# Turning q and k ahead of the products with values, and copying them ahead of the outputs

### Which function is being tuned?

```python
def _layer(x, wqkv, qs, ksc, wo, lg, lb, w1, b1, w2, b2):
    h = shift_token(x)
    q, k, v = jnp.split(h @ wqkv, 3, axis=-1)          # 8 heads of 64
    q, k, v = (to_heads(q), to_heads(k), to_heads(v))
    q = l2norm(q) * qs
    k = l2norm(k) * ksc
    q, k = rotary_xpos(q, k)
    o = local_attention(q, k, v)    # windows of 64, each sees itself and the one before
    x = x + merge_heads(o) @ wo
    h = layernorm(shift_token(x)) * lg + lb
    a, g = jnp.split(h @ w1 + b1, 2, axis=-1)
    return x + (a * gelu(g)) @ w2 + b2

x = x + 0.5 * local_layers(layernorm(x))
x = x + global_attention(layernorm(x))
x = x + 0.5 * local_layers(layernorm(x))
```

### What was edited?

In each slot TensorE now turns q and k before the products with values, and ScalarE copies q and k before the outputs. In slots 0, 2 and 3 the copy of the outputs also moves behind the copy of q and k; in slot 1, where q and k are copied ahead of the inverse norms, it moves behind both. JOBS follows the new order, so that q, k and the outputs use other banks of the four than before.

```diff
-        JOBS = [("v", 0), ("o2", 0), ("qkt", 0), ("qkt", 1), ("g", 0), ("g", 1), ("pt", 0), ("pt", 1), ("g", 2),
-                ("v", 1), ("o2", 1), ("qkt", 2), ("qkt", 3), ("a", 0), ("a", 1), ("pt", 2), ("pt", 3), ("a", 2),
-                ("v", 2), ("o2", 2), ("qkt", 4), ("qkt", 5), ("w2", 0), ("pt", 4), ("pt", 5), ("wo", 0),
-                ("v", 3), ("o2", 3), ("qkt", 6), ("qkt", 7), ("mean", 0), ("pt", 6), ("pt", 7), ("var", 0), None, None]
+        JOBS = [("v", 0), ("qkt", 0), ("qkt", 1), ("o2", 0), ("g", 0), ("g", 1), ("pt", 0), ("pt", 1), ("g", 2),
+                ("v", 1), ("qkt", 2), ("qkt", 3), ("o2", 1), ("a", 0), ("a", 1), ("pt", 2), ("pt", 3), ("a", 2),
+                ("v", 2), ("qkt", 4), ("qkt", 5), ("o2", 2), ("w2", 0), ("pt", 4), ("pt", 5), ("wo", 0),
+                ("v", 3), ("qkt", 6), ("qkt", 7), ("o2", 3), ("mean", 0), ("pt", 6), ("pt", 7), ("var", 0), None, None]
...
                     if tile0 is not None:
                         project_qk(s)
                         project_v(s)
+                    turn_qk(s)
                     weigh_values(s)
-                    turn_qk(s)
...
                     squares(s)
                     if s != 1:
                         keep_values(s)
-                    keep_outputs(s)
                     if s == 1:
                         keep_qk(s)
                     inverse_norms(s)
                     if s != 1:
                         keep_qk(s)
+                    keep_outputs(s)
                     if s == 0:
                         gelu(0)
```

### What did one profiled run look like?

The page is one execution under the profiler, slowest core; times in us unless marked ns, Lnnn a source line. Parts: engine busy times, 40 slices in busy tenths (PEclk is TensorE's granted clock), DMA queues, the critical chain, the costliest instruction groups (busy, mean ns, idle before and its releaser), DMA issues. The chain is left out here.

```text
span 2507.3 us, 52491 instructions
## 1 busy us (share of the span) xinstructions
PE 2192.4 (87%) x17232; PEld 1134.3 (45%) x17232; DVE 1786.3 (71%) x2855; ACT 1494.4 (60%) x3102; POOL 982.4 (39%) x844
## 2 busy tenths in 40 slices
PE   4799999999998767999999999866999999999986
PEld 2455555555554233444444444323555555555553
DVE  3677777777776367777777777536777777787772
ACT  4567767767767323555555555525667667677663
POOL 0666657666665020000000000005766666666660
PEclk9899999999999877999999999969999999999997
DMA  3011011110101021111111111000111011110011
GB/s 93 20 25 22 21 25 37 30 31 21 25 21 22 29 81 54 34 34 34 34 35 34 34 35 35 18 28 18 24 22 24 21 41 27 31 25 21 21 24 38
DMA packets 58213, 78.17 MB, mean 31 GB/s; under 512 B 9684, under 2 KB 28968, under 8 KB 58120
## 3 DMA queue, kind: packets, MB, share of 16 engines
q1 hardware_dynamic: 58120, 76.95, 11.8%
HBM read 34.06 MB, written 8.39 MB: 17 GB/s over the span
## 5 line engine op out<-in xcount | busy, mean ns | idle before, releaser
L1145 DVE TENSOR_REDUCE nm<-psr 128x1 f32<-128x512 f32 (+3 forms) x768 | 415.6, 555 | 156.4 <-PE psr L772 127.7
L1461 POOL TENSOR_TENSOR pr<-pr,psum_e 128x512 f32<-128x512 f32 x256 | 261.5, 1043 | 434.9 <-DVE psum_e L932 434.9
L1474 POOL TENSOR_TENSOR t<-qkn,rope_n 128x512 f32<-128x512 f32 x256 | 395.4, 1567 | 83.6 <-DVE qkn L954 83.6
L1443 POOL TENSOR_TENSOR rope_n<-ropec,scl 128x128 f32<-128x128 f32 x32 | 16.2, 507 | 758.5 <-DMA scl<-qkscale 758.5
L1309 ACT ACTIVATE prT<-psr 128x512 f32<-128x512 f32 x256 | 142.8, 595 | 262.4 <-PE psr L631 261.4
L769 PE MATMUL psr<-pr,prT 96*128 96x512 bf16 (+3 forms) x768 | 256.8, 336 | 44.2 <-DVE nm L1145 32.1
L1321 ACT ACTIVATE pr<-ps,nmax 128x128 f32<-128x128 f32 x1024 | 278.6, 390 | 5.3 <-DVE nmax L982 4.8
L586 PE MATMUL ps<-wqkv_s,hs 128*128 128x512 f32 x512 | 248.2, 608 | 25.8 <-DVE hs L919 9.1
L1393 ACT ACTIVATE t<-ps 128x1024 f32<-128x1024 f32 (+3 forms) x256 | 207.2, 863 | 103.5 <-PE ps L783 103.4
L1480 POOL TENSOR_TENSOR t<-t 128x512 f32<-128x512 f32 x128 | 221.0, 1726 | 88.8 <-DVE t L964 80.6
L1393 ACT ACTIVATE qkn<-ps 128x512 f32<-128x512 f32 (+3 forms) x256 | 105.8, 437 | 209.4 <-PE ps L786 203.6
(11 more groups left out here) (145 smaller groups left out, 4360.8 us busy)
## 6 DMA issues: line engine op xcount, KB each, us to landing
vprev<-vown SPq DMA_DIRECT2D x260, 128.0 KB, 2.3
prT<-scratch SPq DMA_DIRECT2D x64, 144.0 KB
pr<-scratch SPq DMA_DIRECT2D x192, 48.0 KB
wqkv_s<-wqkv SPq DMA_DIRECT2D x4, 768.0 KB, 4.4
scratch<-qT SPq DMA_DIRECT2D x24, 128.0 KB, 2.3
scratch<-oT SPq DMA_DIRECT2D x24, 128.0 KB, 2.3
prT<-stack_tail SPq DMA_DIRECT2D x64, 48.0 KB
prT<-x SPq DMA_DIRECT2D x8, 256.0 KB, 3.2
```

The costliest lines, as they stand in the source:

```text
L1145: dve.tensor_reduce(nm[:, u % 2, half, t:t + 1], psr[:, bank, 0:cols_n], axis=AX, op=ALU.max, negate=True).then_inc(p1_max.sem, 1)
L1461: pool.tensor_tensor(half, half, psum_e[:, b % 2, 1, 4 * h:4 * h + 4].unsqueeze(2).broadcast_to([P, 4, P]), ALU.mult).then_inc(p_norm.sem, 1)
L1474: pool.tensor_tensor(dst, src, tab, ALU.mult).then_inc(t2_done.sem, 1)
```

### How fast was the old version?

| what | value |
|---|---|
| median of three runs | 2497.23 us |
| the profiled execution, and its span in the trace | 2509.04 us, 2507.3 us |
| granted TensorE clock, mean | 0.957 |
| TensorE busy | 2192.4 us, 87% |
| VectorE busy | 1786.3 us, 71% |
| ScalarE busy | 1494.4 us, 60% |
| GpSimd busy | 982.4 us, 39% |
| copy of the outputs (L1270), mean of one | 613 ns |
| copy of k (L1299), mean of one | 612 ns |

### What was predicted before the run?

No engine was taken as full: one chain through all of them bounds a tile, ending in slot 2's wait for rotated k. A loss of 1.1 less 0.1 to 0.3 us over 32 tiles gave 2526 us, between 2505 and 2540.

### Faster or slower?

Change in run time: +1.5%.

The median after is 2537.18 us (2532.78 to 2540.26, four runs) against 2498.04 us of the kernel before in the same measurements. The ratio is 1.0147, with a 95% interval of 1.0118 to 1.0176: 37 us lost, 29 to 44. The profiled execution has a span of 2534.5 us, a granted clock of 0.964 and TensorE again busy for 87% of the span. The clock was not lower than before (0.957), so it is not what cost the time. The spans of the two profiled executions differ by only 27 us, because the one before, at 2509 us, was 11 us slower than its median.

What follows compares the result with a forecast made beforehand.

Steps and rivals of the forecast that it cites:

- ScalarE's copies: Slots 1 and 3: k's copy loses the 0.6 us outputs copy ahead; if that set the pace, 0.75 us per tile off.
- In slot 0 nothing changes: Slot 0: ScalarE waits 1.46 us for the sum of squares, products with values fill TensorE's idle time; no gain.
- The forecast sum of 29 us: Whole kernel: 1.1 us less 0.1 to 0.3 per tile, over 32 tiles, a loss of 25 to 32 us.
- the products' term: Slot 2: products with values no longer fit in the wait for rotated k; about 1.1 us lost per tile.
- what slots 1 and 3 give back: Slots 1 and 3: the turn of q and k gains up to 1.1 us, but only 0 to 0.3 per tile counts.

### Why was the prediction right?

It forecast 2526 us, between 2505 and 2540, and slower at 0.80; 2537 us was measured.

The main cause: in slot 2 of every tile TensorE reaches the turn of q and k before GpSimd has rotated k, and that wait lies on the chain that sets the tile's period. Before the change, TensorE spent the wait on the products with values. After it, TensorE waits idle and does those products behind the turn. The new order in slot 2 alone took 2539.8 us, where the kernel before took 2502.6 (1.46% slower, interval 1.20 to 1.73). The new order in the other three slots alone took as long as the kernel before (ratio 1.0001, interval 0.9986 to 1.0015). The run with slot 2 alone also moved ScalarE's copies and gave that slot other banks. The copies moved alone, in all slots, cost nothing. Other banks were not tried alone in slot 2; but there both turns begin 0.05 us behind the rotation that they wait for, so a bank is not what held them.

- *Rotated k in slot 2 is what TensorE waits for, and the change doesn't make it come sooner.* Right. The add of k begins 9.58 us behind the squares of slot 1 in both traces.
- *The products with values, 1.08 us, come out of the wait and onto the chain, once per tile.* Right in place, slightly small in size: the tile's period grew by 1.25 us, from 46.87 to 48.12. The products account for 1.08 us of it (509.70 to 510.78). The start of the MLP products moved by 1.17 us, and their group became 0.11 us longer (2.85 against 2.74). With the products put between the turn of q and that of k, half in the wait, the period grew by 0.51 us and the kernel was 0.68% slower than before. So the loss goes by how much of these products still finds room in the wait.
- *The earlier turn in slots 1 and 3 gives back 0 to 0.3 us per tile, and the sum takes off 0.1 to 0.3.* The lower end, nothing, was right, and the sum took off too much: with the new order in slots 0, 1 and 3 the period was 46.86 us, against 46.87 before. The scores of slot 1 do come 0.49 us sooner. But the turn of the probabilities behind them waits for GpSimd's normalising, which begins 3.77 us behind the squares as before, and 0.05 us is left.
- *In slot 0 nothing changes.* Right. TensorE waits there too (0.31 us for q and 0.47 us for k), but it then does the products with values in the time in which it used to wait for the copy of k (that wait falls from 1.33 to 0.81 us), and with the new order in slots 0, 1 and 3 no time is lost.
- *The forecast sum of 29 us.* It took 32 tiles at 0.8 to 1.0 us; the trace gives 1.25 us, at most 40 us over 32 tiles, and the runs 37 us (29 to 44). Both small misses, in the products' term and in what slots 1 and 3 give back, point the same way, so the time lies near the upper end of the range.
- *ScalarE's copies.* They were taken to be off the chain, and are: ScalarE's new order alone, with TensorE as before, was not slower (ratio 0.9982, interval 0.9968 to 0.9996).

TensorE did not take the products with values ahead of the waiting turn. In the trace it is idle for 0.71 and 0.47 us in front of the two halves of the turn, and the products come only after, although they ran ahead of the turn at that point in the trace before. The Trainium skill states it in "PSUM — Partial Sum Buffer", section "Engine vs sequencer instructions": "MATMULs start and complete in program order". The trace agrees with it, by these 0.71 and 0.47 us.

What was also not tried is to bring rotated k of slot 2 forward; that the loss would go with the wait is argued from the runs above, not shown.

### What carries over to other kernels?

Before moving a job on an engine that works in order, ask what that job was covering. Here 1.1 us of products cost nothing in front of a wait that sets the pace, because they fitted into it, and 1.25 us per tile behind it. Count only the waits that lie on the chain: the same reordering in the three other slots made TensorE wait as well, in two of them, and cost nothing, and the scores that it brought forward by 0.49 us met another engine's wait at once.

### What did the runs show of the hardware?

GpSimd's add of rotated k, the same 128x512 operation each time, takes 1.27 or 1.28 us in 29 of its 128 places, 1.68 to 1.78 us in 71, and 2.16 or 2.17 us in 27, all in slot 2, where it sets the pace. The trace after, slot 2, slot 3 and slot 0 of the next tile:

```profile
503.09 2.50 POOL L1474 TENSOR_TENSOR t<-qkn,rope_n 128x512 f32<-128x512 f32 x2
504.50 2.17 DVE L964 TENSOR_TENSOR t<-qkn,rope_n 128x1024 f32<-128x1024 f32 x1
...
506.90 2.16 POOL L1480 TENSOR_TENSOR t<-t 128x512 f32<-128x512 f32 x1 [1.31 <-DVE t L964]
507.25 0.68 DVE L973 TENSOR_TENSOR t<-t 128x512 f32<-128x512 f32 x1
...
517.75 1.27 POOL L1480 TENSOR_TENSOR t<-t 128x512 f32<-128x512 f32 x1 [2.75 <-DVE t L964]
...
530.77 0.69 DVE L973 TENSOR_TENSOR t<-t 128x512 f32<-128x512 f32 x1 [1.16 <-POOL t L1474]
530.90 1.69 POOL L1480 TENSOR_TENSOR t<-t 128x512 f32<-128x512 f32 x1 [0.17 <-POOL t L1474]
```

The longer ones run beside VectorE's add of rotated q (L973), which also reads two SBUF tiles, and they end a fixed time behind it: 1.13 us in slot 2 (509.06 less 507.93) and 1.13 us in slot 0 (532.59 less 531.46). In all 99 places of this trace where the two overlap for over half a microsecond it is 1.12 to 1.14 us. It goes the other way as well: VectorE's product ahead of the add (L964) takes 1.22 us in slot 3 and 2.17 us in slot 2, where it ends 1.08 us behind GpSimd's products (L1474; 506.67 less 505.59). The Trainium skill, "SBUF — State Buffer", section "SBUF: two separate sides", says that a VectorE operation with two SBUF inputs and a GpSimd operation that reads SBUF exclude one another for a whole instruction. The trace agrees, with these 1.13 and 1.08 us: the longer one of a pair ends behind the other by 0.14 us less than it takes by itself (1.27 and 1.22 us), as if it had begun its work only then. By the records GpSimd's add begins first in slot 2 (506.90 against 507.25) and is still the one that is held up; the runs don't show why. Rotated k of slot 2 is late by both meetings. No run moved the operations apart, so this is a reading and not a cause that was shown.
